# Drain orders, region clears, idle matmuls and the FFN tail of a routed attention kernel

## What was changed

The region clears leave the hand-over: ScalarE's queue now clears whole regions in steps 2 to 7, and GpSimd waits for them ahead of its last `prod1`. Idle matmuls stand at five places in TensorE's drain. The drain orders of VectorE, GpSimd, ScalarE and TensorE are new. The FFN loops are unrolled; VectorE adds the token in one instruction with the scaling, reads eleven owners ahead, and TensorE's order is h, transpose of the next, y of the one before. The first half of the shared expert is loaded first on SyncE's queue, and the down weights of the first two experts behind their gate and up weights.

```diff
+            gate_up_half(2, experts[E, :, 0:2 * F], 0)
+            sp.dma_start(cb[:].rearrange("p b e -> p (b e)"), cond).then_inc(cond_in, 16)
             gate_up_half(2, experts[E, :, 0:2 * F], 1)
...
+            for k in range(TOP_K):
+                sp.dma_start(down[slot_of(0, k)][:], first_experts[k][:, 2 * F:3 * F]).then_inc(...)
...
-            end_regions(sp, range(0, E, 2))
             sp.wait_ge(rr_owner, 2)
-            sp.wait_ge(empty_out, 16 * (E + 1))
+            at_slot = sp.value_load(source[0:1, 0:1], min_val=0, max_val=E * REGION)
             sp.wait_ge(scattered, 16 * TT)
...
# GpSimd, drain
             pipeline(step)
+            pool.wait_ge(empty_out, 16 * (E + 1))
             prod1(7)
+            values(6, 0)
             values(6, 1)
-            values(6, 0)
-            scatter(0, 0, 4)
+            scatter(0, 0, 2)
             values(7, 0)
-            scatter(0, 4, 10)
+            scatter(0, 2, 10)
...
# GpSimd, FFN
-            tiles(pool, LEAD, SLOT_TILES, add_x1)
+            for t in range(SLOT_TILES):
+                pool.wait_ge(out_done, t + 1)
+                store(t % RING)
...
# ScalarE
+            def clear_region(e):
+                act.dma_start(slot_dram[e * REGION:(e + 1) * REGION, :].rearrange("(t p) w -> p t w", p=128),
+                              empty[:].unsqueeze(1).broadcast_to([128, REGION // 128, ROW])).then_inc(empty_out, 16)
...
+                if 2 <= n < B:
+                    clear_region(n)
+                if n in (3, 5):
+                    clear_region(n // 2 - 1)
...
             take_q1(7)
+            exponential(6)
+            take_kv0(7)
             route_exp(0)
-            take_kv0(7)
-            exponential(6)
...
-            end_regions(act, range(1, E, 2))
...
# TensorE, drain
+            def keep_warm(n):
+                pe.wait_ge(hid_done, NU * B)
+                for _ in range(n):
+                    pe.matmul(idle_out, ones_b[:], ones_b[:, 0:1].broadcast_to([128, 512]), start=True, stop=True)
...
             qkv0_mm(7)
-            route_count(0)
+            keep_warm(12)
             mixed_turn(5)
             out_proj(5)
+            route_count(0)
+            keep_warm(12)
             token_rows(5)
+            keep_warm(24)
             mixed_turn(6)
             out_proj(6)
             token_rows(6)
+            keep_warm(15)
             mixed_turn(7)
             out_proj(7)
             route_count(1)
             token_rows(7)
             route_count(2)
+            keep_warm(28)
...
# TensorE, FFN
-            tiles(pe, LEAD, SLOT_TILES, ffn_tile)
...
+            slots_t(0)
+            for t in range(SLOT_TILES):
+                ffn_h(t)
+                if t + 1 < SLOT_TILES:
+                    slots_t(t + 1)
+                if t >= 1:
+                    ffn_y(t - 1)
+            ffn_y(SLOT_TILES - 1)
...
# VectorE, start
+            split_x()
+            dve.wait_ge(cond_in, 16)
+            nc.vector.max(c_top[:, 0, :], cb[:, 0, :]).then_inc(top_done, 1)
...
# VectorE, drain
             make_x1(4)
+            values_sum(5, 1)
             scores(6, 1)
-            values_sum(5, 1)
+            route_sub(0)
             maximum(6)
-            route_sub(0)
             subtract(6)
+            values_sum(5, 0)
             normalise(5)
-            values_sum(5, 0)
+            mix_tokens(5)
+            prod0(7)
             route_onehot(0)
-            mix_tokens(5)
+            route_prob(0)
+            scores(7, 0)
             scores(7, 1)
-            prod0(7)
-            route_slots(0)
-            scores(7, 0)
-            route_prob(0)
+            make_x1(5)
             maximum(7)
             subtract(7)
-            make_x1(5)
+            route_slots(0)
+            values_sum(6, 0)
             values_sum(6, 1)
-            values_sum(6, 0)
...
-            route_sub(1)
             normalise(7)
             mix_tokens(7)
+            route_sub(1)
...
# VectorE, FFN
+            def ffn_out(t):
+                q = t % RING
                 dve.wait_ge(y1_done, t + 1)
-                nc.vector.tensor_scalar(z[q % 2], y1[q % 2], srow[q][:, PROB:PROB + 1], None, ALU.mult).then_inc(z_done, 1)
+                nc.vector.scalar_tensor_tensor(srow[q][:, X1:X1 + D], y1[t % 2], srow[q][:, PROB:PROB + 1], srow[q][:, X1:X1 + D],
+                                               ALU.mult, ALU.add).then_inc(out_done, 1)
...
             for t in range(HOT_AHEAD):
-                ffn_hot(0, t)
-            tiles(dve, LEAD, SLOT_TILES, ffn_tile)
+                ffn_owner(t)
+                ffn_hot(t)
+            for t in range(HOT_AHEAD, OWNERS_FIRST):
+                ffn_owner(t)
+            for t in range(SLOT_TILES + 2):
+                if t < SLOT_TILES:
+                    ffn_st(t)
+                if t + HOT_AHEAD < SLOT_TILES:
+                    if t + HOT_AHEAD >= OWNERS_FIRST:
+                        ffn_owner(t + HOT_AHEAD)
+                    ffn_hot(t + HOT_AHEAD)
+                if t >= 2:
+                    ffn_y1(t - 2)
+                    ffn_out(t - 2)
```

More of the change, by code:

```diff
@@ L32 @@
 HOT_AHEAD = 3
-OWNED = SLOT_TILES + HOT_AHEAD
-LEAD = SLOT_TILES % RING
+OWNERS_FIRST = 11
+OWNED = SLOT_TILES
 WARM_UP = 14
@@ L163, in adaln_program @@
         y1 = [hid[:, i, 0:D] for i in (0, 1)]
-        z = [hid[:, i, D:2 * D] for i in (0, 1)]
         route_bank = gu_bank[1][:, 0, :]
         l_exp = route_bank[:, 0:TT * E].rearrange("p (t e) -> p t e", e=E)
-        l_max, l_first = (route_bank[:, TT * E + i * TT:TT * E + (i + 1) * TT] for i in (0, 1))
+        l_max, l_first, slot_f = (route_bank[:, TT * E + i * TT:TT * E + (i + 1) * TT] for i in (0, 1, 2))
+        idle_out = gu_bank[0][:, 1, :]
         max_at = (x0[:, 3 * D:3 * D + 2 * NH], gu_bank[0][:, 0, 0:2 * NH])
@@ L200, in adaln_program @@
         s = {n: sem(n) for n in names.split()}
[L202 removed]
+        rr, rr_sub, rr_exp, rr_onehot, count_mm, rr_slot, rr_owner, rr_cols, parts_ready, ids_copied = (
             sem(n) for n in ("rr", "rr_sub", "rr_exp", "rr_onehot", "count_mm", "rr_slot",
[L204 to L205 removed]
+                             "rr_owner", "rr_cols", "parts_ready", "ids_copied"))
+        scattered, ffn_in, hot_done, st_mm, st_done, h_mm, h_done, fy_mm, y1_done, out_done = (
             sem(n) for n in ("scattered", "ffn_in", "hot_done", "st_mm", "st_done", "h_mm", "h_done", "fy_mm",
[L207 removed]
+                             "y1_done", "out_done"))
         row_in, stored = ([sem(f"{n}{i}") for i in range(RING)] for n in ("row_in", "stored"))
@@ L213, in wait, with fills @@
                 eng.wait_ge(semaphore, value)
[L216 to L229, removed]
+        def fills(t):
+            return 16 * (t // RING) + 16
         def pipeline(step):
@@ L267, in adaln_program @@
         h_bank, st_bank, fy_bank = g_bank, [x0, x1], [x2, y_bank]
[L269 to L274, removed]
         block = ctx.enter_context(nc.Block())
@@ L290, in _ @@
             sp.wait_ge(chosen_done, 1)
+            first_experts = []
+            for k in range(TOP_K):
+                e = sp.value_load(chosen[0:1, 0, k:k + 1], min_val=0, max_val=E - 1)
+                first_experts.append(experts[bass.ds(e, 1)].rearrange("a p f -> p (a f)"))
+                gate_up_half(k, first_experts[k][:, 0:2 * F], 0)
+                gate_up_half(k, first_experts[k][:, 0:2 * F], 1)
+            sp.dma_start(c[:, 0:FOLD_W], consts[:, 0:FOLD_W]).then_inc(fold_in, 16)
+            for k in range(TOP_K):
+                sp.dma_start(down[slot_of(0, k)][:], first_experts[k][:, 2 * F:3 * F]).then_inc(down_in[slot_of(0, k)], 16)
             def expert_load(b, k):
@@ L294, in expert_load @@
                 src = experts[bass.ds(e, 1)].rearrange("a p f -> p (a f)")
[L295 to L300, removed]
+                sp.wait_ge(gu_lo_done[k], split_to(b - 1))
+                sp.dma_start(gu[k][:], src[:, 0:2 * F]).then_inc(gu_in[k], 16)
                 if b >= 2:
@@ L324, in _ @@
                 sp.dma_start(fw[:, e, :], ffn[e]).then_inc(ffn_in, 16)
-            end_regions(sp, range(0, E, 2))
             sp.wait_ge(rr_owner, 2)
-            sp.wait_ge(empty_out, 16 * (E + 1))
+            at_slot = sp.value_load(source[0:1, 0:1], min_val=0, max_val=E * REGION)
             sp.wait_ge(scattered, 16 * TT)
             for t in range(SLOT_TILES):
-                wait(sp, stored[t % RING], fills(0, t - RING))
-                at_slot = sp.value_load(source[0:1, t:t + 1], min_val=0, max_val=E * REGION)
+                if t > 0:
+                    at_slot = sp.value_load(source[0:1, t:t + 1], min_val=0, max_val=E * REGION)
+                if t >= RING:
+                    sp.wait_ge(stored[t % RING], fills(t - RING))
                 sp.dma_start(srow[t % RING], slot_dram[bass.ds(at_slot, 128), :]).then_inc(row_in[t % RING], 16)
             for t in range(SLOT_TILES - RING, SLOT_TILES):
```

(98 more changed lines are left out.)

25 lines of the change are left out of this document (2 added, 23 removed).

## The program it belongs to

```python
# x: (8, 256, 128) f32; cond_8: (8, 8)
def cond(x):       # two of 8 experts per batch, chosen from cond_8, and a shared one
    ...            # sum of weight * (gelu(x @ gate) * (x @ up)) @ down
def attn(x):       # per token: 16 heads attend to 16 heads, head size 8
    q, k, v = ...
    att = softmax(einsum('bthd,btgd->bthg', q, k) / sqrt(8))
    return einsum('bthg,btgd->bthd', att, v).reshape(B, T, D) @ Wout + bout

x = x + attn(cond(x))
t = (x @ W_base.T + b_base + 2 * lora(x, cond_8)).reshape(-1, 128)   # 2048 tokens
p = softmax(t @ switch_w + switch_b)
e = argmax(p)                                   # one of 8 FFN experts per token
y = gelu(t @ w1[e] + b1[e]) @ w2[e] + b2[e]
x = x + (y * max(p)).reshape(8, 256, 128)
```

## Where the time went without the edit

| | |
|---|---|
| median of 3 runs | 268.5 us (268.42 to 269.87) |
| profiled execution: time, span | 268.19 us, 266.4 us |
| busy: PE, DVE, ACT, POOL | 211.1, 203.7, 117.4, 194.5 us |
| main stage 30 to 170 us, busy PE, DVE, ACT, POOL | 122.77, 131.95, 71.80, 131.04 us |
| main stage, TensorE clock; DMA share; GB/s | 0.95; 0.28; 97 |
| clock of each stretch of 5 us from 170 to 205 us | 0.50 |
| clock from 205 to 210, and of each stretch from 210 to 260 us | 0.55, and 1.00 |
| 195 to 200 us: busy PE, DVE, POOL; DMA share | 0.00, 2.82, 1.50 us; 0.95 |

### One profiled run, no edit

One profiled execution on the slowest core, in us unless ns is written; L12 is line 12 of the kernel. 1 busy time (PEld: TensorE's weight loads), 2 busy tenths in 40 slices (PEclk: granted clock), 3 DMA queues, 4 the chain that ended last, 5 costly groups with the idle time before them and its releaser, 6 DMA issues.

```text
span 266.4 us, 4731 instructions
## 1 busy us (share of the span) xinstructions
PE 211.1 (79%) x1379; PEld 177.4 (67%) x1380; DVE 203.7 (76%) x345; ACT 117.4 (44%) x243; POOL 194.5 (73%) x110
## 2 busy tenths in 40 slices
PE   7899999999899999999999711343601899989950
PEld 2879888898788978878878410221401899879950
DVE  3968679599999999999999899998361366546530
ACT  4644355649349366484493320021100565546530
POOL 1133678999999999999999998497440057657772
PEclk9999999999999999999999965555555799999995
DMA  4993401503323233033000591112172313233200
GB/s 159 297 399 121 171 19 54 185 2 118 118 63 90 85 121 118 1 122 118 1 2 0 216 418 77 41 41 102 65 234 71 106 26 109 67 102 69 75 26 0
DMA packets 14389, 28.04 MB, mean 105 GB/s; under 512 B 2319, under 2 KB 8209, under 8 KB 14368
## 3 DMA queue, kind: packets, MB, share of 16 engines
q1 hardware_dynamic: 11872, 23.61, 26.8%
q0 software_dynamic: 1504, 3.23, 3.5%
q10 hardware_dynamic: 992, 0.94, 1.2%
HBM read 23.32 MB, written 4.91 MB: 106 GB/s over the span
## 4 chain that ended last, share of the span: by engine, by line
POOL 28%; PE 22%; issue 21%; DVE 18%; DMA 4%; ACT 3%; SPq 2%; POOLq 1%; ACTq 0%; DVEq 0%
POOL pv_prod L384 8%; POOL out L426 7%; POOL qk_prod L374 6%; DVE mixed L1068 5%; PE y_bank L646 4%; POOL gu_lo L360 4%; DVE score L1044 4%; POOL pv_prod L434 3%; PE gu_bank L829 3%; PE gu_bank L631 2%; PE gu_bank L632 2%; PE gu_bank L633 2%; PE x L840 2%; DMA gu<-in_experts 2%; DVE hid L927 1%
## 5 line engine op out<-in xcount | busy, mean ns | idle before, releaser
L631 PE MATMUL gu_bank<-xt_hi,gu_hi 128*128 128x256 f32 x192 | 61.7, 322 | 1.7 <-DVE gu_lo L888 1.6
L632 PE MATMUL gu_bank<-xt_lo,gu_hi 128*128 128x256 f32 x192 | 53.6, 279 | 0.0
L633 PE MATMUL gu_bank<-xt_hi,gu_lo 128*128 128x256 f32 x192 | 53.5, 279 | 0.0
L466 ACT ACTIVATE gelu<-gu_bank 128x512 f32<-128x512 f32 x48 | 28.7, 597 | 42.7 <-PE gu_bank L633 42.4
L646 PE MATMUL y_bank<-hid,down 128*128 128x256 f32 x192 | 46.6, 379 | 0.0
L927 DVE SCALAR_TENSOR_TENSOR hid<-gu_bank,weight,gelu 128x512 f32<-128x512 f32 x48 | 35.1, 742 | 9.3 <-ACT gelu L466 6.7
L631 PEld LDWEIGHTS gu_bank<-xt_hi,gu_hi 128*128 128x128 f32 x192 | 36.2, 189 | 5.4 <-issue 1.8
L360 POOL TENSOR_TENSOR gu_lo<-gu,gu_hi 128x1024 fp32r<-128x1024 f32 x14 | 34.1, 2434 | 7.1 <-ACT gu_hi L460 7.1
L374 POOL TENSOR_TENSOR qk_prod<-qkv 128x2048 f32<-128x2048 f32 x8 | 36.7, 4585 | 2.2 <-ACT qkv L510 2.2
L646 PEld LDWEIGHTS y_bank<-hid,down 128*128 128x128 f32 x192 | 34.6, 189 | 5.3
L1044 DVE TENSOR_REDUCE score<-qk_prod 128x256 f32<-128x2048 f32 x16 | 36.4, 2275 | 1.4 <-POOL qk_prod L374 1.3
(11 more groups left out here) (158 smaller groups left out, 349.3 us busy)
## 6 DMA issues: line engine op xcount, KB each, us to landing
gu<-in_experts SPq DMA_DIRECT2D x14, 512.0 KB, 3.7
fw<-in_ffn SPq DMA_DIRECT2D x8, 578.0 KB, 7.1
down<-in_experts SPq DMA_DIRECT2D x17, 256.0 KB, 3.9
pv_prod<-slot_dram SPq DMA_DIRECT2D x23, 133.0 KB, 2.1
gu<-in_experts SPq DMA_DIRECT2D x5, 256.0 KB, 3.5
xt<-in_x_t SPq DMA_DIRECT2D x1, 896.0 KB, 7.5
slot_dram<-empty SPq DMA_DIRECT2D x5, 133.0 KB, 3.6
slot_dram<-empty ACTq DMA_DIRECT2D x4, 133.0 KB, 3.1
```

Of the source, the lines that this page charges most:

```text
L631: pe.matmul(o, gu_hi[i][:, a:a + 128], xt_hi[:, cols], start=True, stop=False)
L632: pe.matmul(o, gu_hi[i][:, a:a + 128], xt_lo[:, cols], start=False, stop=False)
L633: last = pe.matmul(o, gu_lo[i][:, a:a + 128], xt_hi[:, cols], start=False, stop=True)
```

## A guess before measuring

The main stage, with DVE and POOL busy nearly throughout, should keep its length, and TensorE should pace the FFN. Gains and costs of 2 + 1.5 + 1.5 + 4.5 + 1 - 1 = 9.5 us gave 259.0 us, range 254.0 to 264.5.

## Measured

The edit saved 3.1% of the run time.

The new kernel takes 259.24 us (median of 10 runs, 258.23 to 262.14) against 268.4 us of the kernel before (10 runs beside it): a ratio of 0.969, with a 95% interval of 0.9645 to 0.9741. Ratios and their intervals leave out slow runs (such as that of 262.14 us here and one of 264.59 us of the kernel with slot numbers in SBUF), so they are not the quotients of the medians. The forecast was 259.0 us.

The account below looks back on a forecast made before the run.

Parts of the forecast that it names:

- FFN, 4.5 us forecast: In the FFN, TensorE sets the pace without GpSimd's add and loop boundaries: about 5 us, less 0.5 for owner reads.
- Idle matmuls should keep it at 1.00: In the drain, idle matmuls hold the clock and halve some 4 us of last transposes and projections; 1.5 us counted.
- the first h blocks also halve: At the FFN's start, first h blocks fall from 1.92 to 1.06 us at full clock: 1.5 us in all.
- Hand-over, 2 us forecast: Without clears ahead, rows arrive near 201; eight owner reads of 0.45 us put first h near 204, not 206.2.
- Costs of the clears, 1 us forecast: Clearing whole regions writes 9.6 MB during the main stage and issues from ScalarE; 1 us allowed as a cost.
- Start: about 0.5 us from the earlier first load: At the kernel's start, the earlier first load gains about 0.5 us.
- 0.5 from the drain's new order: In the drain, the new order of work gains 0.5 us.
- The strongest way to slower: Clock stays at 0.50, 91 idle matmuls hold up real ones, clears delay expert loads: 271 us; chance of slower 0.06.

## Looking back

### Why the prediction came out right, and which of its steps failed

The total was right: 259.0 us forecast, 259.24 measured. It is a sum in which errors cancelled, so that it came this close is partly luck. The main causes, by taking one part at a time out of the new kernel (GpSimd's release from the add is the largest):

| part taken out | time | ratio to the kernel before | worth |
|---|---|---|---|
| none (the new kernel) | 259.24 us | 0.9693 (0.9645 to 0.9741) | |
| GpSimd adds the token and stores a tile late again | 262.71 us | 0.9829 (0.9749 to 0.9908) | 3.7 us |
| no idle matmuls | 261.53 us | 0.9788 (0.9709 to 0.9868) | 2.5 us |
| slot numbers in SBUF instead of PSUM | 261.75 us | 0.9766 (0.9652 to 0.9879) | 2.0 us |
| old order of the engines in the FFN | 259.74 us | 0.9698 (0.9623 to 0.9772) | 0.1 us |
| clears back at the hand-over | 258.45 us | 0.9665 (0.9587 to 0.9744) | -0.8 us |
| owners read in turn, not eleven ahead | 257.68 us | 0.9619 (0.9555 to 0.9682) | -2.0 us |

The worth is the ratio's distance from 0.9693, times 268.4 us. Only the first is clear of the new kernel's interval. That of the slot numbers rests on the trace as well, where the last batch's mixed tokens came 2.1 us later. The measured outcome thus rests in the main on three parts, and GpSimd's release from the add in the FFN is the largest: 3.7 us by the time, of which the trace shows 1.5 as a longer tail, and 1.7 us when the add is put back on top of the old order (0.9762 against 0.9698). Moving the clears brought nothing in the new kernel, nor did unrolling the loops in the kernel before. The worths add up to 5.5 us of the 8.2; the rest no run isolates. Some 1.2 us of it lie in the drain, which took 38.7 us before and 37.5 in the new kernel with its slot numbers in SBUF.

- **FFN, 4.5 us forecast from the 54.3 us between the first h block and the last store: 4.8 measured** (49.5 us). The forecast also took 1.5 us off for the first h blocks at full clock, which lie in the same stretch and were in the 4.5 already, so it asked for 6.0 us there. The period of 1.90 us and the pace by TensorE came as forecast. The reason given, GpSimd's add and the loops' boundaries, holds in its first half. With the loops alone unrolled in the kernel before, the time was 267.54 us, the ratio 0.9986. With the add alone put back, the last store fell from 1.6 to 3.1 us behind the last y block, as in the kernel before (3.0). So this tail is 1.4 of the 4.8 us; the other 3.4 lie ahead of the last y block. Of them the unrolled loops gave 2.0 in their one trace and nothing in the time. TensorE's waits for late rows in the middle of the FFN, 1.15 us before, did not go with the loops (1.38 us), and were gone with the new kernel's other parts, 0.23 us at most even with the old order and the add put back. One of these parts is untested: SyncE now reads each row block's slot number ahead of its wait, where before 0.74 us passed from that read to the transfer's issue. It stays open as a rival for the part of the late rows.
- **"Idle matmuls should keep it at 1.00", 1.5 us, and "the first h blocks also halve", 1.5 us: this step failed in the trace.** The clock was granted at 0.50 from 160 to 165 us, although TensorE ran idle matmuls through most of it, at 0.66 on average from 190 to 195, and at 0.58 from 200 to 205, where TensorE waited for VectorE behind the last of them; the first h block took 2.05 us, not 1.06. With 15 idle matmuls at half clock in the way, the last transposes started 1.7 us late, which ate most of what the faster ones behind them gave (the projection 0.70 us instead of 1.22). Mixed tokens to owners fell only by 0.3 us. Yet without them the kernel took 2.3 us more (261.53), of which its trace shows 0.6; that was the fastest of its four executions, and by their mean clock (0.880 to 0.892 against 0.900) the others ran some 4 to 11 us longer at half clock (estimate from the means), which can be the remainder but isn't shown. In the kernel with GpSimd's add put back, whose drain is the same, the clock was at 1.00 from 160 to 175 us, so what they give differs from run to run. The Trainium skill ("TensorE: Matmul & The Clock Gate", "What's actually happening") says the clock gate has only two states, and the moment it turns varies from run to run. The traces agree with both: each lists the clock at 1.00 or 0.50 only, so that 0.58 and 0.66 are means, and the same idle matmuls met 0.50 in one execution and 1.00 in another.
- **Hand-over, 2 us forecast: 1.2 measured** from owners to first h (9.2 to 8.0 us). Rows came at 199.7 us, better than the 201 forecast, but VectorE's eight reads of owners (the expert of a slot tile) took 0.61 us each, not 0.45, and held the copy of the first rows to 202.39. The mis-sized term was read from a row in which a read lay under a running copy, so that only part of it showed as idle time. With the reads in turn the first h block came 5.8 us behind the owners, and the kernel took 257.68 us. The Trainium skill ("DMA: Bandwidth & Descriptors", "Latency and other measured facts") puts a tensor_load at about 600 ns at the least. The trace differs: of the 0.61 us from one read to the next the load took 0.30, and the rest was work on the register and issue.
- **Costs of the clears, 1 us forecast for "9.6 MB": 2.5 us measured, and this term was mis-sized.** A row has 266 numbers, 1,064 bytes, so a region of 2,176 rows takes 2,261 KB and the eight of them 18.5 MB; the bytes written rose from 4.91 to 22.34 MB, as the eight tiles of empty rows at the hand-over went. With the clears back at the hand-over the main stage ended 1.5 us and the last batch's mixed tokens 2.5 us earlier. The DMA share between 30 and 170 us rose from 0.28 to 0.77, and GpSimd stood 3.70 us for the clears' end. Behind the mixed tokens the moved clears saved 2.1 us. The kernel with them at the hand-over took 258.45 us, so moving them brought nothing. The split rests on one trace of each: the main stage ended at 147.8 to 148.4 us in seven kernels with the moved clears, and at 146.3 to 147.2 in three without.
- **"Start: about 0.5 us from the earlier first load": not seen.** With the clears back at the hand-over and the earlier load kept, the main stage ended at 146.31 us, against 146.36 before.
- **"0.5 from the drain's new order": the drain gave 3.3 us, and the forecast didn't see why.** The move of ten slot numbers per partition from SBUF to PSUM was part of the change and was passed over. With the numbers in SBUF their cast took 2.68 us before and 3.09 us when put back, ending each time with GpSimd's running product; from PSUM it takes 0.17. The Trainium skill ("SBUF — State Buffer", "Who interferes with whom") states that a VectorE cast in a mode that uses two SBUF ports and a GpSimd instruction exclude each other for the whole of the one that came first, and that otherwise an instruction with one SBUF input doesn't contend; the three timelines agree with it.
- **The strongest way to slower**, a clock at 0.50 with idle matmuls in the way and late expert loads, was at work in part: 1.7 us of hold-up and 1.5 us in the main stage. It was far from 271 us, most likely because TensorE had little else to do in that time, which no run isolates.

### What to carry to other kernels

Read a long small instruction in the rows (2.68 us for ten numbers) as a wait for something, and look at what ended with it: one operand moved to PSUM was worth about 2 us here. Work that is taken off the critical path into a busy stage is paid there; 18.5 MB of clears put into the main stage and drain cost as much there (2.5 us) as they saved behind (2.1 us). Reads of registers on an engine cost their full time when they stand in a row (0.61 us each) and part of it when they stand behind an instruction that still runs (0.25 to 0.54 us of idle time). Before two traces are compared, compare their clock in the same stretch: the old order of the FFN seemed to cost 1.2 us, and its trace ran 4 us longer at half clock there.

### What the runs showed of the hardware

- A cast of 10 numbers per partition on VectorE took 0.17 us from PSUM and 2.68 and 3.09 us from SBUF, its end within 0.04 us of the end of GpSimd's product of 4.5 us.
- Idle matmuls of 512 columns, twelve in 5.3 us, filled the stretch from 161 to 167 us, while the granted clock was 0.50 until 165 and 0.83 over the next 5 us; in another run it was 1.00 throughout.
- While whole regions were cleared in rows of 1,064 bytes, the median gate and up load took 6.5 us to land instead of 3.7; the main stage, whose loads are issued well ahead, grew only by 1.5 us in 147.
- A register read on VectorE took 0.61 us from one to the next when several stood in a row: 0.30 the load, 0.18 work on the register, the rest issue.
- From the first h block to the last y block of the same 23 tiles it took 47.0 us with the clock at 1.00 throughout, 47.7 to 47.9 us with 3 to 5 us of it at 0.50, and 48.9 to 49.2 us with 7 to 9 us.
- Two turns of an eight-tile loop on four engines, against the same 16 tiles unrolled, cost no time that the runs can tell (ratio 0.9986, 0.9953 to 1.002).
